# Causal attention in a two-layer kernel: the query and key projections of a later group moved from the end of a step into its second and third batch

### Which function is being tuned?

```python
def _L1_attn_ref(x, w_attn, w_proj):     # B, T, D = 2, 512, 256; H = 16, HD = 16
    qkv = x @ w_attn
    q, k, v = jnp.split(qkv, 3, axis=2)
    ...
    att = jnp.einsum('bhqd,bhkd->bhqk', q, k) * (1.0 / math.sqrt(HD))
    causal = jnp.tril(jnp.ones((Tc, Tc), dtype=bool))
    att = jnp.where(causal[None, None], att, -jnp.inf)
    att = jax.nn.softmax(att, axis=-1)
    y = jnp.einsum('bhqk,bhkd->bhqd', att, v)
    ...
    return y @ w_proj
x = x + _L1_attn_ref(_layernorm(x, axis=-1), L1_attn_w_attn, L1_attn_w_proj)
```

### Which lines change?

In steps 1 to 5, the query projection stands after the second pair of score and weight in batch 1, the key projection at the same place in batch 2. Both leave the place ahead of the last pv. The copies of the results (queries by ScalarE, keys by VectorE) and the turns of the two PSUM banks follow the same list, so they move with them. Steps 0 and 6 to 9 stay as they are.

```diff
 BATCH = 4
 NBATCH = NUNIT // BATCH
+SPREAD = {1: "q", 2: "k"}
...
                 if 1 <= step <= NG and 1 <= k <= NBATCH:
                     order.append(("w", step - 1, BATCH * (k - 1) + (i + 2) % BATCH))
+                if 1 <= step <= NG and i == 1 and step // 2 + 1 < NQ and k in SPREAD:
+                    order.append(("proj", SPREAD[k], (step // 2 + 1, step % 2)))
             if k == 0 and step >= 2:
                 order.append(("yb", step - 2, 0))
...
             if 1 <= step <= NG and k in (3, 5):
-                if k == NBATCH + 1 and step // 2 + 1 < NQ:
-                    order += [("proj", which, (step // 2 + 1, step % 2)) for which in "qk"]
                 order += [("pv", step - 1, BATCH * (k - 3) + i) for i in range(2 * BATCH)]
```

### Where does the old version spend its time?

The page is one execution under the profiler, slowest core; times in us unless marked ns, Lnnn a source line. Parts: engine busy times, 40 slices in busy tenths (PEclk is TensorE's granted clock), DMA queues, the critical chain, the costliest instruction groups (busy, mean ns, idle before and its releaser), DMA issues. The chain is left out here.

```text
span 1599.1 us, 31096 instructions
## 1 busy us (share of the span) xinstructions
PE 1458.8 (91%) x10256; PEld 1060.4 (66%) x10256; DVE 1100.5 (69%) x2693; ACT 800.5 (50%) x2367; POOL 751.6 (47%) x1035
## 2 busy tenths in 40 slices
PE   3689999999999999999999999997899899988997
PEld 2358677686777767877778677786554555555675
DVE  5569788788797887978878789774544445535445
ACT  1547667666666575765756666754110133331121
POOL 0535576565666655667566566664000122222232
PEclk8779999999999999999999999999999978787999
DMA  1220221212212112122121221110210810000413
GB/s 43 74 65 21 53 51 43 53 21 54 63 30 52 47 38 61 22 53 49 45 52 21 53 59 34 33 26 1 76 30 20 335 50 1 1 1 30 143 54 113
DMA packets 128653, 82.67 MB, mean 52 GB/s; under 512 B 92304, under 2 KB 110992, under 8 KB 128368
## 3 DMA queue, kind: packets, MB, share of 16 engines
q1 hardware_dynamic: 125152, 73.46, 17.0%
q0 software_dynamic: 2256, 6.18, 1.1%
q10 hardware_dynamic: 1088, 1.05, 0.2%
HBM read 62.90 MB, written 17.74 MB: 50 GB/s over the span
## 5 line engine op out<-in xcount | busy, mean ns | idle before, releaser
L903 DVE SCALAR_TENSOR_TENSOR dr_acc<-dr_pp,dr_wh,dr_acc 128x509 f32<-128x509 f32 (+2 forms) x384 | 277.6, 744 | 67.3 <-ACT dr_acc L763 61.2
L1122 PE MATMUL dr_pp<-xnT,dr_wh 128*128 128x512 f32 x512 | 241.3, 605 | 10.5 <-DMA dr_wh<-in_w_head 5.3
L763 ACT ACTIVATE dr_acc<-dr_pp,dr_wh 128x512 f32<-128x512 f32 x128 | 86.4, 691 | 140.0 <-PE dr_pp L1122 136.1
L1122 PEld LDWEIGHTS dr_pp<-xnT,dr_wh 128*128 128x128 f32 x512 | 93.9, 194 | 94.2 <-issue 76.1
L698 POOL TENSOR_TENSOR dr_dT<-dr_rows,dr_hs 128x512 f32<-128x512 f32 x64 | 66.6, 1040 | 146.3 <-issue 110.0
L1277 PE MATMUL dr_pp<-dr_wo,xn 128*128 128x256 f32 x512 | 121.3, 380 | 4.1 <-issue 4.1
L718 POOL TENSOR_TENSOR dr_ds<-dr_dl,dr_hs 128x512 f32<-128x512 f32 x48 | 50.6, 1053 | 154.3 <-ACT dr_dl L866 154.3
L1154 PE MATMUL dr_pp<-dr_wh,xnT 128*128 128x256 f32 x512 | 121.5, 387 | 0.0
L1277 PEld LDWEIGHTS dr_pp<-dr_wo,xn 128*128 128x128 f32 x512 | 93.4, 190 | 21.3 <-issue 11.4
L1154 PEld LDWEIGHTS dr_pp<-dr_wh,xnT 128*128 128x128 f32 x512 | 97.5, 195 | 13.5 <-issue 1.0
L730 POOL TENSOR_TENSOR xn<-xn,dr_zs 128x512 f32<-128x512 f32 x64 | 81.5, 1273 | 44.8 <-DVE xn L1097 44.8
(11 more groups left out here) (291 smaller groups left out, 3634.7 us busy)
## 6 DMA issues: line engine op xcount, KB each, us to landing
dr_rows<-gt_rows SPq DMA_DIRECT2D x64, 256.0 KB, 3.7
dr_wh<-in_w_head SPq DMA_DIRECT2D x16, 776.0 KB, 4.8
ex_w<-in_moe SPq DMA_DIRECT2D x18, 608.0 KB, 13.2
dr_wo<-in_w_out SPq DMA_DIRECT2D x16, 256.0 KB, 2.9
dr_sorted_x<-ex_zero SPq DMA_DIRECT2D x1, 3999.0 KB, 29.0
so_xt<-dr_sorted_x SPq DMA_DIRECT2D x3, 1032.0 KB, 10.6
m_w<-in_moe SPq DMA_DIRECT2D x8, 384.0 KB, 3.1
dr_blocks_l<-dr_nl SPq DMA_DIRECT2D x128, 16.0 KB, 1.7
```

The costliest lines, as they stand in the source:

```text
L763: act.activation(acc[q][:], flat(ps), ACT.Identity, scale=wh[at.ps][:, tap:tap + 1]).then_inc(s_first[q], 1)
L903: ins = dve.scalar_tensor_tensor(acc[q][:, back:], flat(ps)[:, 0:S - back], wh[at.ps][:, col:col + 1], acc[q][:, back:], ALU.mult, ALU.add)
L1122: mm = pe.matmul(flat(ps), wh[at.ps][:, w0:w0 + P], k.xnT[:, kt, b * S:(b + 1) * S], start=(kt == 0), stop=(kt == KT - 1))
```

### What were the times without the change?

| | us |
|---|---|
| timed runs | 1596.02, 1605.68, 1608.38 |
| span of the profiled execution | 1599.1 |
| TensorE (PE) matmul busy | 1458.8 (91%) |
| VectorE (DVE) busy | 1100.5 (69%) |
| ScalarE (ACT) busy | 800.5 (50%) |
| GpSimd (POOL) busy | 751.6 (47%) |

### What was expected?

TensorE was taken to set the pace in the five changed steps. Hiding (1.5 us) plus clock (6 us) gave 7.5 us off 1605.7, so 1598 us, 8 times in 10 between 1588 and 1608 us.

### Did it help?

Faster: a run takes 0.52% less time than it did.

The changed kernel takes 1593.41 us against 1603.35 us (medians of 20 runs each). The ratio is 0.9948 with a 95% interval of 0.9931 to 0.9965, so the gain is 8.3 us (0.0052 x 1603.35), between 5.6 and 11.1 us; the medians alone are 9.9 us apart. The profiled execution has a span of 1591.7 us; TensorE's busy time is 1445.6 us, VectorE's 1098.9, ScalarE's 800.6 and GpSimd's 752.2, and the mean granted clock of the whole span rose from 0.948 to 0.969.

A forecast was written before the change was run, and what follows sets the result against it.

The forecast's parts named there:

- clock term: In the batches of attention steps, moved full-width projections would hold TensorE's granted clock: 2 x 3 = 6 us saved.
- half of the cases: Four of the five changed steps show some low clock, costing up to 3.66 us each; projections hold it in half.
- hiding term: Mid-batch, projections partly fill TensorE's waits for VectorE to free a bank: about 0.3 us per step net, 1.5 over five.
- price at the end of the step: Last probability blocks of each step, formerly covered by the projections, are now waited for: about 0.5 us less gain.
- way to the slower side: In five steps the clock falls anyway, projections run unhidden at 7.2 us: 18 us lost, 1624 us; slower by over 1%: 0.05.

The follow-up runs named there:

- second pair: The kernel before and the changed kernel, both unchanged, each profiled a second time; the changed kernel's steps 2 to 5 took 18.43, 18.43, 18.44 and 20.12 us.

### Why the prediction held, and which of its steps failed

The prediction said 1598 us, faster by 7.5 us, as the sum of 1.5 us from hiding and 6 us from the clock. The time came out 8.3 us faster and in the range, but the two terms were both off, and in opposite directions: the clock gave more, and hiding took time in place of saving it. That the sum came out so near is partly luck.

**The main cause is TensorE's granted clock.** In the steps before the change it fell from 1.00 (2.4 GHz) to 0.50 (1.2 GHz) in batch 1 or 2 and came back only near the pv in the middle of the step or with the projections at its end; most steps took 20 to 23 us, where the one undisturbed step took 17.58. With the query projection in the middle of batch 1 the clock stayed at 1.00 in 12 of 16 steps of four profiles; without it, in 1 of 16. With the query projection moved alone the kernel took 0.9888 of the time before (17.9 us less) and all four steps looked at took 17.2 us; with the key projection alone in batch 2 the ratio was 1.0026, and with the two in batches 2 and 3 it was 1.0018, and both intervals include 1. So a projection in batch 1 is what counts; one that comes later comes too late. The key projection was never put into batch 1, and whether it would do the same there is not shown. The Trainium skill, "TensorE: Matmul & The Clock Gate", section "HAM oscillation — how this bites in real kernels", tells of loops that lose the clock anew at each turn because bursts of matmuls are parted by waits, and advises to reorder the loop so that TensorE stays warm. The repeated fall agrees with the traces here, and the remedy agrees in kind: here a wide projection was put among short matmuls. The cause by waits isn't seen: where the clock fell in steps 2 to 5, the longest idle time of the matmuls shown was 0.28 us (with modelled ends).

**The clock term was mis-sized.** The prediction held that the projections would keep the clock in half of the cases, worth 2 x 3 = 6 us. The clock gave more. Counted over steps 2 to 5 as the time above a step at full clock (17.58 us before, 18.43 us after), the loss to the clock fell from 9.86 to 1.66 us in the first pair of profiles, by 8.2 us, and from 17.38 to 1.70 us in the second pair, by 15.7 us. The whole attention shrank by less, by 8.0 us (184.14 to 176.14) and by 8.7 us (184.65 to 175.99): the new order costs time in each step, and stages that the change doesn't touch came out with different clocks. In the second pair, for one, step 7 took 14.47 us before and 18.19 us after.

**The hiding term had the wrong sign.** The prediction took 0.3 us a step off: VectorE and ScalarE would empty the ring of score and weight banks while a projection ran, and TensorE would wait less. At full clock the step became 0.85 us longer: 18.43 against 17.58 us. Three orders at full clock split that up. From the turn of the output to the turn of the maxima a step took 11.70 us before, 13.04 with the query projection inside and 15.50 with both. From there to the next turn of the output it took 5.88, 4.17 and 2.93 us.

| per step, at full clock | cost in the batches | saved at the end | net |
|---|---|---|---|
| query into batch 1 | +1.34 us | -1.71 us | -0.37 us |
| key into batch 2 | +2.46 us | -1.24 us | +1.22 us |
| both | +3.80 us | -2.95 us | +0.85 us |

So the move into the batches paid at full clock for the query projection and not for the key projection. Of the 8.5 us by which the attention was shorter with the query projection moved alone (167.66 us) than with both, steps 2 to 5 make 6.6 us: 4 x 1.22 = 4.9 us for the key projection's move, and 1.7 us for the one step that lost the clock for a while. The rest lies in the steps ahead of and behind these. The timeline of the kernel after shows the difference at VectorE's end of the two insertions (the bracket gives the idle time before, and what ended it):

```profile
1321.16 1.98 PE L1990 MATMUL at_m<-xnT,at_w 128*128 128x512 f32 x4
...
1321.60 0.60 DVE L2141 CUSTOM_DVE_ANT_0 at_u<-at_u,at_mask 128x384 f32<-128x384 f32 x1
...
1322.12 0.14 DVE L2141 DVE_READ_ACCUMULATOR2_ANT at_mx<- 128x1 f32 x1
...
1324.02 0.57 DVE L2141 CUSTOM_DVE_ANT_0 at_u<-at_u,at_mask 128x384 f32<-128x384 f32 x1 [1.76 <-PE at_u L2003]
...
1326.10 0.14 DVE L2141 DVE_READ_ACCUMULATOR2_ANT at_mx<- 128x1 f32 x1
1326.11 1.98 PE L1990 MATMUL at_m<-xnT,at_w 128*128 128x512 f32 x4
...
1328.14 0.75 DVE L2130 TENSOR_SCALAR at_kT<-at_m,at_mask 128x512 f32<-128x512 f32 x1 [1.90 <-PE at_m L1990]
...
1328.80 0.42 DVE L2141 CUSTOM_DVE_ANT_0 at_u<-at_u,at_mask 128x256 f32<-128x256 f32 x1
```

When the query projection starts at 1321.16 us, VectorE has work until 1322.26, and idles 1.76 us after it. When the key projection starts at 1326.11, VectorE is done within 0.13 us: nothing is left to hide behind, it idles 1.90 us, and its copy of the keys (0.75 us) then stands ahead of the next maximum. From the turn of the output to the turn of the maxima, VectorE was busy for 8.51 us before, 8.53 with the query projection inside and 9.15 with both. So the query's move added 1.32 us of idle time there, and the key's 1.84 us of idle time and 0.62 us of work, which is its copy. Of the 1.12 us by which the key's move cost more, the copy is thus about half; that the other half comes from the missing backlog fits the timeline, but no run here separates the two. The waits for a bank, from which the prediction took its estimate (6.4 us over the attention before, and 7.7 us after), say nothing of the work left at that place. The Trainium skill, "TensorEngine Tiling (Array Packing)", section "Key Properties", says that a change of the tiling mode drains TensorE; the 32-row matmuls behind the query projection begin only at 1323.07, about when it is over (1321.16 + 1.98 = 1323.14 by modelled ends). The trace agrees with it; no run here separates that drain.

**The price at the end of the step was about right.** The prediction counted 0.5 us for a new wait for the last probability blocks, which the projections had covered. The end shrank by 2.95 us for 3.60 us of projections, so 0.65 us came back, 0.48 us of it in the last pv, which took 1.34 us in place of 0.86.

**The way to the slower side came true in part elsewhere.** The prediction's way to a slower kernel was that the clock would fall all the same and the projections would run at half of it. A projection in the batches at half clock took up to 3.78 us instead of 1.98, in the orders without one in batch 1; in the changed order this happened in one step of each profile (3.51 and 3.68 us), the one of about 20.1 us.

What stays open is why step 5 lost the clock for a while in both profiles of the changed kernel, around the start of its query projection, why it didn't with the query projection alone, and why one step of the kernel before kept it. Nor does a run separate what it is about a projection in batch 1 that keeps the clock, its width or the break that it makes in the stream of 32-row matmuls: nothing but projections was put there.

### What carries over to other kernels?

Look at the granted clock stage by stage before reading a gain from moved work: a step of the same instructions took between 17.58 and 22.67 us here, and the larger part of the effect of an order was which of them it got. A piece of wide work placed ahead of where the clock falls can be worth more than its own length, and each piece needs its own account: here the first of two moved projections brought 17.9 us alone, and the second took about half of that back. A wait for a buffer says that the consumer is behind at that moment; look whether it has a backlog at the very place of the insertion, and which engine's copy moves along with the inserted work.

### What did the runs show of the hardware?

Step 7, which no order here changes and which has no projections, took 14.47 us at a clock of 1.00 in one execution of the kernel before and 18.25 us at 0.72 in another. The clock fell while TensorE's records, with modelled ends, show it nearly always busy with 32-row matmuls: in a step with the key projection alone moved, 1.47 of 1.75 us in the stretch of the fall and 1.75 of 1.75 after it. And the attention's first query projection began between 1248.01 and 1258.93 us in the eight profiles, though the code ahead of it is the same; this spread of 10.9 us is larger than the gain of 8.3 us, so a single span couldn't have shown it, while the length of the attention did.
